# Folded attention output, a mixture entry batch by batch, and a layers' entry in closed form, with idle products placed anew

## The chip, the cores and the metric

The program runs on one core of a Trainium2 chip. The metric is the time of one execution on the device in microseconds (us). TensorE is called PE here, its weight loads PEld, VectorE DVE, ScalarE ACT, GpSimd POOL and SyncE SP. PEclk is the TensorE clock that was granted: 1.00 is 2.4 GHz, 0.50 is 1.2 GHz.

## What is computed

Two batches go through a token stage (an image tokenizer of two linear-attention layers), an attention stage, a mixture of 8 experts, eight softmax-attention layers and a second mixture. The stages that the change touches, cut to what matters:

```python
h = h + attn(_layernorm(h))          # attention stage
#   q, k, v = heads of x @ w_qkv.T ; q and k each divided by their L1 norm over the tokens
#   kv = einsum('bhnd,bhne->bhde', k, v); out = einsum('bhnd,bhde->bhne', q, kv)
#   return out @ w_proj.T + b_proj
h = h + ffn(_layernorm(h))           # mixture: rms_norm, router, softmax, best 2 of 8,
#   y = sum_e p_e * (silu(x @ gate_e) * (x @ up_e)) @ down_e, returns y + residual
h = h + layers(_layernorm(h))        # eight layers: x = x + msa(layernorm(x)); x = x + mlp(layernorm(x))
```

There are 12 heads of 16 columns, 192 columns in all (two chunks of 128 and 64), and 288 tokens in each batch, kept as six tiles of 96 tokens (three of each batch). `H` is the running sum, `xn` a normalized copy, `xT` that copy turned.

## The kernel before, in words

Each engine runs a program of its own, written out by hand, and they meet at semaphores. An engine takes its instructions in the written order, so whatever stands behind a waiting instruction waits too. Nothing is scheduled by a planner, but the layers' code is written once as steps (`class Steps`), and each engine fills in its part of every step.

*Attention stage* (`attn_tensor`, `attn_scalar`, `attn_vector`). PE forms q (turned, `a_qT`) and k and v of each tile (`a_kv`, copied by ACT, L789). DVE takes |k| of each tile (L809) and the sum of |q| (L814). PE then makes, for each batch b and chunk m, the head products kv (L757) and beside them the column sums of |k| as products with one column (L760). DVE turns each into a masked and scaled block (`a_ctx`, six small instructions, L819 to L825), PE multiplies it with `a_qT` (L769), ACT copies (`a_attT`, L794), and twelve products with the projection weights (L704, two for each tile) give the output, which DVE adds to `H` (L829).

*Mixture entry* (`mix_tensor`, `mix_scalar`, `mix_pool`, `mix_vector`). When all six tiles are added, DVE takes their statistics, POOL the power (-1/2) of the variance, DVE applies it (L179), PE turns it (`turn_twice`, L889), DVE scales it into `xT` (L1103), and ACT and DVE split it into a high and a low part (L908, L914, L917). DVE also makes the low parts of the first expert's weights (L1073) and `m_in` (L179), then works through the choice of the two experts (L1051 to L1123). Only behind that stands `mid(0, 0)` (L1083), the first product of silu and up, for which the third pair of PE's products waits (L900, `product(0, 4)`).

*Layers' entry* (`begin`, `project`, `layers_vector`). After the last of the six `add`s (L1093) DVE normalizes `H` to `R` (L179), then `R` of batch 0 to `xn` (L1714), with a round over POOL for each. Then come the turn (L1473), the queries and keys (L1486), a transfer into `qk_stack`, and the first scores (L1509).

*Idle products* (`idle_products`, L320) multiply two constants, 128 x 128 by 128 columns, into a bank that is free: 17 ahead of the attention stage, 16 ahead of the mixture, 35 ahead of the layers. The profile shows two MATMULs for each float32 product, so 16 products are x32. *Presets* (L711 to L729) are ACT's writes of constants into parts of `qk_stack`, `v_ext`, `probs` and others, which the layers need.

## Time and profile before

| | us |
|---|---|
| median of 3 runs | 1131.12 (1123.57 to 1131.49) |
| the profiled execution | 1134.68 |
| its span | 1132.9 |
| mean granted TensorE clock | 0.969 |
| PE busy | 1038.0 (92%) |
| DVE busy | 722.1 (64%) |
| ACT busy | 544.8 (48%) |
| POOL busy | 82.2 (7%) |

A busy engine is one with an instruction in it; a PE that runs at half its clock is busy too. So the busy share tells little here, and the times at which a stage's steps follow each other tell more. Times within the trace count from the start of the span.

### The profile page before, as it was taken

To read this page: it belongs to the slowest core of one execution; us is meant where nothing else is said; L and a number is where in the kernel's file an instruction comes from. 1 tells how busy PE (TensorE), PEld (TensorE's weight loads), DVE (VectorE), ACT (ScalarE), POOL (GpSimd) and SP (SyncE) were. 2 spreads that over 40 slices of the span, in tenths; PEclk is the share of its full clock that TensorE was granted. 3 is DMA by queue.
4 is the path that set the end of the run, shared out by engine and by line. 5 is a ranking of instruction groups with operands and counts; after the bars stand their busy time and mean duration, and the time that the engine had idled before them with its cause. 6 is when DMAs were issued, how large, how long until landed. Compare 5 with 4: busy or idle time off the path is not lost.

```text
span 1132.9 us, 19854 instructions
## 1 busy us (share of the span) xinstructions
PE 1038.0 (92%) x7215; PEld 812.9 (72%) x7215; DVE 722.1 (64%) x1749; ACT 544.8 (48%) x960; POOL 82.2 (7%) x136
## 2 busy tenths in 40 slices
PE   6988999999799999999999999999999998899998
PEld 3767579998456756766766766766666765799997
DVE  0876468676756666666665666666666665387775
ACT  0453564441255355356356356455445545575552
POOL 1001010000000010010100100100100000100000
PEclk9999969999599999999999999999999999999999
DMA  9300012321121031031031031031031030323200
GB/s 343 93 1 1 1 39 78 94 61 50 48 59 43 7 102 42 6 102 47 0 102 47 0 102 47 0 102 47 0 102 47 0 92 1 113 78 99 63 8 16
DMA packets 36943, 64.77 MB, mean 57 GB/s; under 512 B 7224, under 2 KB 22880, under 8 KB 36128
## 3 DMA queue, kind: packets, MB, share of 16 engines
q1 hardware_dynamic: 36896, 64.13, 20.0%
q8 instruction: 31, 0.51, 0.2%
q14 instruction: 16, 0.13, 0.0%
HBM read 41.78 MB, written 0.44 MB: 37 GB/s over the span
## 4 chain that ended last, share of the span: by engine, by line
PE 75%; DVE 12%; ACT 6%; issue 5%; DMA 1%; POOL 0%; ACTq 0%; SPq 0%; DVEq 0%
PE bank L704 11%; PE bank L900 10%; PE bank L1585 9%; PE bank L1536 8%; PE bank L1550 6%; PE bank L1509 5%; PE bank L968 3%; PE bank L2094 3%; ACT probs L1637 3%; PE bank L1486 2%; PE bank L1473 2%; DVE minus_max L1753 2%; PE bank L1557 2%; PE bank L328 1%; PE bank L2095 1%
## 5 line engine op out<-in xcount | busy, mean ns | idle before, releaser
L1753 DVE TENSOR_REDUCE minus_max<-bank 96x2 fp32r<-96x576 f32 x288 | 211.6, 749 | 73.7 <-PE bank L1509 71.7
L1637 ACT ACTIVATE probs<-bank 96x576 f32<-96x576 f32 x288 | 170.4, 642 | 58.9 <-PE bank L1536 54.6
L1509 PE MATMUL bank<-qk_stack 127*96 127x288 f32 x576 | 163.2, 370 | 10.3 <-DVE minus_max L1753 8.0
L1536 PE MATMUL bank<-qk_stack 128*96 128x288 f32 x576 | 121.5, 323 | 24.8 <-ACT probs L1637 23.5
L1536 PEld LDWEIGHTS bank<-qk_stack 128*96 128x96 f32 x576 | 74.7, 164 | 85.4 <-ACT probs L1637 77.2
L1509 PEld LDWEIGHTS bank<-qk_stack 127*96 127x96 f32 x576 | 86.2, 169 | 48.4 <-DVE minus_max L1753 27.3
L704 PE MATMUL bank<-xT,w 128*128 128x288 f32 x384 | 114.0, 423 | 6.8 <-ACT xT L1610 6.8
L1585 PE MATMUL bank<-w,hidT 128*96 128x192 f32 x576 | 110.1, 328 | 0.7 <-ACT hidT L1644 0.7
L1550 PE MATMUL bank<-probs,v_ext 128*32 128x288 f32 x1152 | 100.6, 421 | 2.3 <-ACT probs L1637 0.4
L1585 PEld LDWEIGHTS bank<-w,hidT 128*96 128x96 f32 x576 | 89.2, 163 | 4.0 <-issue 2.8
L1644 ACT ACTIVATE hidT<-bank,m_cols 128x288 f32<-128x288 f32 x96 | 48.1, 502 | 84.4 <-PE bank L704 84.4
L704 PEld LDWEIGHTS bank<-xT,w 128*128 128x128 f32 x384 | 69.8, 196 | 22.7 <-issue 6.8
L1610 ACT ACTIVATE xT<-bank,m_cols 128x288 f32<-128x288 f32 (+1 forms) x32 | 17.1, 584 | 99.2 <-PE bank L1473 99.2
L900 PE MATMUL bank<-xA_parts,gate_up_parts 128*128 128x288 f32 x288 | 56.9, 308 | 2.7 <-DVE gate_up_parts L1073 1.5
L1630 ACT ACTIVATE shift_rows<-bank 6x288 fp32r<-6x288 f32 x32 | 12.5, 392 | 88.7 <-PE bank L1520 88.7
L2207 ACT ACTIVATE mid<-bank,b_cols 128x576 f32<-128x576 f32 (+1 forms) x49 | 31.9, 666 | 40.2 <-PE bank L900 40.0
L2269 DVE TENSOR_TENSOR hid_low<-mid,hid_high 128x576 fp32r<-128x576 f32 (+1 forms) x61 | 37.0, 628 | 21.7 <-ACT hid_high L2187 21.3
L1678 POOL TENSOR_TENSOR veps<-mv,eps 128x3 f32<-128x3 f32 x32 | 6.3, 196 | 592.0 <-DVE mv L1708 592.0
L900 PEld LDWEIGHTS bank<-xA_parts,gate_up_parts 128*128 128x128 f32 x288 | 45.9, 198 | 3.1 <-issue 1.6
L1740 DVE SCALAR_TENSOR_TENSOR qk_parts<-bank,p_cols,qk_parts 96x288 fp32r<-96x288 f32 x64 | 30.2, 509 | 27.4 <-ACT qk_parts L1625 27.4
L1550 PEld LDWEIGHTS bank<-probs,v_ext 128*32 128x32 f32 x1152 | 22.7, 108 | 31.0 <-ACT probs L1637 13.5
L1714 DVE TENSOR_SCALAR xn<-R,mv,rstd 96x192 f32<-96x192 f32 x96 | 30.6, 372 | 21.2 <-POOL rstd L1680 21.2
(327 smaller groups left out, 1928.1 us busy)
## 6 DMA issues: line engine op xcount, KB each, us to landing
qk_stack<-qk_parts SPq DMA_DIRECT2D x96, 216.0 KB, 3.6
w<-in_w SPq DMA_DIRECT2D x12, 576.0 KB, 5.0
w<-in_w_a SPq DMA_DIRECT2D x12, 384.0 KB, 4.3
patches<-in_patches SPq DMA_DIRECT2D x4, 1024.0 KB, 10.0
gate_up_w<-in_gate_up_a SPq DMA_DIRECT2D x8, 384.0 KB, 3.2
gate_up_w<-in_gate_up_b SPq DMA_DIRECT2D x16, 192.0 KB, 3.8
w<-in_w_b SPq DMA_DIRECT2D x16, 192.0 KB, 4.5
down_w<-in_down SPq DMA_DIRECT2D x8, 288.0 KB, 2.8
```

The lines of the kernel that those rows point to most:

```text
L704: last = nc.tensor.matmul(out_ap, lhs(c), rhs(c), start=(c == 0), stop=(c == 1))
L900: last = nc.tensor.matmul(out_ap, w, x, start=(k == 0), stop=(k == len(passes) - 1))
L968: last = nc.tensor.matmul(bank[0:TILE, 6 + i % 2, 0:D], hid_of(e)[:, x * F1C + c, b, tokens], down_of(e)[:, w, c, :], start=(c == 0 and x ...
L1509: last = nc.tensor.matmul(bank[0:TILE, 2 * (u % 2) + r, 0:TOK], qk_stack[0:SHIFT_ROW, b, 2 * g + r, 0, j * TILE:(j + 1) * TILE], qk_stack[ ...
L1536: last = nc.tensor.matmul(bank[0:TILE, 2 * (u % 2) + r, 0:TOK], qk_stack[:, b, 2 * g + r, 1, t * TILE:(t + 1) * TILE], qk_stack[:, b, 2 * ...
L1550: last = nc.tensor.matmul(bank[32 * r:32 * r + 32, 4 + quad % 2, 0:TOK], v_ext[:, b * NT + t, 4 * quad + r, :], probs[:, (2 * k + r // 2) ...
L1585: last = nc.tensor.matmul(bank[0:TILE, SIDE + j % 2, 0:D], hidT[:, c, j * TILE:(j + 1) * TILE], w2[:, c, :], start=(c == 0), stop=(c == ML ...
L1637: nc.scalar.activation(probs[0:TILE, u % 4, :, :], bank[0:TILE, 2 * (u % 2):2 * (u % 2) + 2, 0:TOK], ACT.Exp, scale=float(DH) ** -0.5).the ...
L1644: nc.scalar.activation(hidT[:, m, :], bank[:, SIDE + m % 2, 0:TOK], ACT.Gelu, bias=m_cols[:, M_B1 + m:M_B1 + m + 1]).then_inc(gelu_ready[b ...
L1753: nc.vector.tensor_reduce(minus_max[:, j, 2 * g:2 * g + 2], bank[0:TILE, 2 * (u % 2):2 * (u % 2) + 2, 0:TOK], AX.X, ALU.max, negate=True). ...
L2094: nc.tensor.matmul(to, high, parts[:, :, c, :], start=(c == 0), stop=False)
L2269: nc.vector.tensor_tensor(hid2_low[:, m, b, :], mid2[:, m, b, :], hid2_high[:, m, b, :].bitcast(F32), ALU.subtract).then_inc(hid2_lo, 1)
```

## The change

Three entries are written anew, and the idle products around them.

1. *Attention.* The mask and the projection are folded: PE forms kv with the sides exchanged (`a_ctxT`), DVE only masks it, PE multiplies it with the projection weights (four products of 192 columns), and ACT scales the result by the reciprocal of the two L1 norms while it copies it (`a_fold`). The twelve output products then take `a_qT` straight. The sums of |k| stand together behind all kv products. The outputs go to six banks (`ATTN_OUT`). The high parts of the first expert's weights and their low parts move up into this stage, for which a tensor `a_below` moves the stage's tensors out of their way.
2. *Mixture entry.* Statistics, power, application, turn, router products, split and the first three products are done for batch 0, then for batch 1, and the adds of the attention's output are woven into them.
3. *Presets.* Five of ACT's presets move into experts 1 to 5, each behind `weights_high` and ahead of `gate(e, 1)`.
4. *Layers' entry.* The first layer's normalized input of batch 0 is formed from `H` at once: the variance of a normalized row follows from the row's own, v / (v + eps), so `xn` needs one statistic and one power of v (1 + eps) + eps^2. It is begun while the last tiles of the mixture are added. `R` is filled in later, between other steps.
5. *Idle products.* 4, 4, 10, 4 and 3 in the attention stage and the mixture entry where 16 stood, and 3 where 35 stood ahead of the layers.

```diff
@@ attn_tensor
+                pe.wait_ge(tv_copied, T_SUM + (b + 1) * NT)
...
-                    for j in range(NT):
-                        last = nc.tensor.matmul(bank[0:n, 2 * b + m, 256:257], a_kabs[:, b * NT + j, m * 128:m * 128 + n],
+            pe.wait_ge(a_kabs_ready, TILES)
+            for m in range(2):
+                n = CH[m]
+                for b in range(B):
                     for j in range(NT):
-                        last = nc.tensor.matmul(bank[0:n, 2 * b + m, 256:257], a_kabs[:, b * NT + j, m * 128:m * 128 + n],
+                        last = nc.tensor.matmul(bank[0:n, SUMS + m, b:b + 1], a_kabs[:, b * NT + j, m * 128:m * 128 + n],
...
+            idle_products(4, 4)
...
-                    nc.tensor.matmul(bank[0:n, 4 + b * 2 + m, 0:TOK], a_ctx[0:n, b, m, 0:n], a_qT[0:n, m, b, :],
-                                     start=True, stop=True).then_inc(a_att_done, 1)
+                    nc.tensor.matmul(bank[0:n, 2 * b + m, 0:D], a_ctxT[0:n, b, m, 0:n], a_proj_w[0:n, m, :],
+                                     start=True, stop=True).then_inc(tfold_done, 1)
+            idle_products(4, 4)
             for i in range(TILES):
...
+                pe.wait_ge(tfold_ready, T_LAYERS * B + 2 * (b + 1))
+                two_chunks(bank[0:TILE, ATTN_OUT[i], 0:D], lambda c: a_qT[0:CH[c], c, b, j * TILE:(j + 1) * TILE],
+                           lambda c: a_fold[0:CH[c], b, c, :]).then_inc(tproj_done, 1)
@@ attn_scalar
-            stack_preset(1, 0)
+            weights_high(act, 0, False)
+            weights_high(act, 0, True)
...
+                    nc.scalar.activation(a_fold[0:CH[m], b, m, :], bank[0:CH[m], 2 * b + m, 0:D], ACT.Identity,
+                                         scale=a_rec[0:CH[m], m, b:b + 1]).then_inc(tfold_ready, 1)
@@ mix_tensor
-            idle_products(4, 16)
-            turn_twice(pe, NORM_M)
...
+            idle_products(2, 10)
+            for b in range(B):
+                turn_twice(pe, NORM_M, b)
+                if b == 0:
+                    idle_products(2, 4)
...
+                if b == 0:
+                    idle_products(2, 3)
+                pe.wait_ge(x_lo, 2 * (b + 1))
+                for u in range(3):
+                    product(0, u, (b,))
@@ mix_scalar
+                if e in (1, 2):
+                    stack_preset(1, e - 1)
+                elif e in (3, 4, 5):
+                    rest_preset(act, e - 3)
                 gate(e, 1)
@@ mix_vector
+            weights_low(0, False, 0)
+            weights_low(0, False, 1)
+            add_projected(dve, 0)
...
+            entry_var(0, entry_in(2))
+            add_projected(dve, 3)
+            add_projected(dve, 4)
+            dve.wait_ge(pool_step, NORM_M + 1)
+            entry_apply(0)
+            entry_in(3)
+            entry_in(4)
+            add_projected(dve, 5)
+            entry_var(1, entry_in(5))
+            entry_turned(0)
+            dve.wait_ge(rstd_ready, NORM_M + 1)
+            entry_apply(1)
             input_low(dve, 0)
...
+            entry_turned(1)
+            input_low(dve, 1)
@@ layers_tensor, layers_pool, layers_vector
-            idle_products(0, 35)
+            idle_products(0, 3)
...
+                def entry_norm(self):
+                    dve.wait_ge(l_rstd[0], 1)
+                    for i in range(NT):
+                        nc.vector.tensor_scalar(xn[:, i, :], H[:, i, :], mv[0:TILE, i, 0:1], rstd[0:TILE, i:i + 1],
+                                                ALU.subtract, ALU.mult).then_inc(l_normed[0], 1)
```

PE, from the last kv products of the attention stage to the end of the stage, before:

```order
L757 MATMUL bank<-a_kv 128x128 x3
L760 MATMUL bank<-ones,a_kabs 128x1 x3
L757 MATMUL bank<-a_kv 64x64 x3
L760 MATMUL bank<-ones,a_kabs 64x1 x3
L769 MATMUL bank<-a_qT,a_ctx 128x288
L769 MATMUL bank<-a_qT,a_ctx 64x288
L769 MATMUL bank<-a_qT,a_ctx 128x288
L769 MATMUL bank<-a_qT,a_ctx 64x288
L704 MATMUL bank<-a_proj_w,a_attT 96x192 x12
L320 MATMUL bank<-ones,ident 128x128 x16
```

The same place now (L705 is `two_chunks`, which was L704):

```order
L762 MATMUL bank<-a_kv 128x128 x3
L762 MATMUL bank<-a_kv 64x64 x3
L770 MATMUL bank<-ones,a_kabs 128x1 x6
L770 MATMUL bank<-ones,a_kabs 64x1 x6
L320 MATMUL bank<-ones,ident 128x128 x4
L778 MATMUL bank<-a_proj_w,a_ctxT 128x192
L778 MATMUL bank<-a_proj_w,a_ctxT 64x192
L778 MATMUL bank<-a_proj_w,a_ctxT 128x192
L778 MATMUL bank<-a_proj_w,a_ctxT 64x192
L320 MATMUL bank<-ones,ident 128x128 x4
L705 MATMUL bank<-a_fold,a_qT 96x192 x12
L320 MATMUL bank<-ones,ident 128x128 x10
```

The twelve sums have moved together behind all the kv products, the four middle products have 192 columns for 288, and eight idle products stand ahead of the outputs.

PE at the mixture entry now, up to the second batch's turn (L914 is `turn_twice`, L925 `five_passes`); before, both batches' turns stood together, then all twelve router products:

```order
L914 MATMUL bank<-ident,xn 128x96 x3
L914 MATMUL bank<-ident,xn 64x96 x6
L320 MATMUL bank<-ones,ident 128x128 x4
L705 MATMUL bank<-router_w,xT 96x8 x6
L320 MATMUL bank<-ones,ident 128x128 x3
L925 MATMUL bank<-xA_parts,gate_up_parts 128x288 x3
L925 MATMUL bank<-xB_parts,gate_up_parts 128x288 x2
L925 MATMUL bank<-xA_parts,gate_up_parts 128x288 x3
L925 MATMUL bank<-xB_parts,gate_up_parts 128x288 x2
L925 MATMUL bank<-xA_parts,gate_up_parts 128x288 x3
L925 MATMUL bank<-xB_parts,gate_up_parts 128x288 x2
L914 MATMUL bank<-ident,xn 128x96 x3
```

Batch 1's turn has moved behind batch 0's first fifteen products, so that batch 1's whole entry stands behind them.

DVE at the layers' entry, from the last adds to the first layer's input, before and then now:

```order
L1093 SCALAR_TENSOR_TENSOR H<-bank,m_prob,H 96x192 [waits down_done] x6
L1822 CAST ident_r<-ident 96x96 [waits m_added]
L159 BN_STATS stats<-H 96x6 x6
L161 MEMSET carrier 1x1 [waits link]
L164 BN_AGGR mv<-stats 96x2 x6
L179 TENSOR_SCALAR R<-H,mv,rstd 96x192 [waits rstd_ready]
L179 TENSOR_SCALAR R<-H,mv,rstd 96x192 x5
L1704 BN_STATS stats<-R 96x6 [waits normed]
L1704 BN_STATS stats<-R 96x6 x2
L1706 MEMSET carrier 1x1 [waits link]
L1708 BN_AGGR mv<-stats 96x2 x3
L1714 TENSOR_SCALAR xn<-R,mv,rstd 96x192 [waits l_rstd0]
```

```order
L1249 TENSOR_SCALAR veps<-mv 128x3 [waits l_var0]
L1128 SCALAR_TENSOR_TENSOR H<-bank,m_prob,H 96x192 [waits down_done] x2
L1232 BN_STATS stats<-H 96x6 [waits m_added] x3
L1236 MEMSET carrier 1x1 [waits link]
L1238 BN_AGGR mv<-stats 96x2 x3
L1927 CAST ident_r<-ident 96x96
L1796 TENSOR_SCALAR xn<-H,mv,rstd 96x192 [waits l_rstd0]
```

Batch 0's statistics stand ahead of the last two adds, and between the last add and `xn` there are three statistics and one aggregation where two rounds over POOL were.

## Rows read from the trace of the kernel before

**Rows 1.** the page: the clock granted to TensorE in 40 equal slices
```profile
PEclk9999969999599999999999999999999999999999
```

**Rows 2.** stretches: us, busy (x) PE, PEld, DVE, ACT, POOL, PEclk, DMA
```profile
131.00:137.30 6.30, 5.99 (x54) 5.02 (x53) 4.98 (x24) 4.27 (x4) 0.00 (x0) 1.00 0.00 0
137.50:154.40 16.90, 16.81 (x49) 9.51 (x48) 5.12 (x24) 14.75 (x14) 1.32 (x1) 0.50 0.00 0
161.40:168.00 6.60, 5.08 (x22) 5.02 (x23) 6.19 (x16) 2.12 (x3) 2.46 (x1) 0.50 0.53 146
284.30:290.90 6.60, 4.93 (x20) 4.13 (x21) 3.53 (x8) 2.63 (x6) 0.00 (x0) 0.50 0.32 91
```

**Rows 3.** timeline, attention: start us, us, line, op [idle before <-releaser]
```profile
137.82 0.28 DVE L825 SCALAR_TENSOR_TENSOR a_ctx<-bank,a_rec,head 64x64 f32<-64x64 f32 x1
...
139.30 10.67 PE L704 MATMUL bank<-a_proj_w,a_attT 128*96 128x192 f32 x24
```

**Rows 4.** groups by line, 131 to 172 us: busy us, mean ns, idle before
```profile
L757 PE MATMUL bank<-a_kv 96*128 96x128 f32 (+1 forms) x24 | 2.9, 257 | 0.0
L760 PE MATMUL bank<-ones,a_kabs 96*128 96x1 f32 (+1 forms) x24 | 2.4, 214 | 0.0
L320 PE MATMUL bank<-ones,ident 128*128 128x128 f32 x32 | 6.0, 373 | 0.0
L889 PE MATMUL bank<-ident,xn 96*64 96x96 f32 (+1 forms) x36 | 2.9, 263 | 0.0
L704 PE MATMUL bank<-router_w,xT 128*96 128x8 f32 x24 | 2.3, 234 | 0.7 <-DVE xT L1103 0.7
```

**Rows 5.** timeline, full clock; last row the chain of waits
```profile
108.59 2.57 PE L434 MATMUL bank<-t_head_w,xT 128*96 128x192 f32 x12
...
273.04 8.00 PE L320 MATMUL bank<-ones,ident 128*128 128x128 f32 x70
...
183.96 6.14 PE bank L900 x46
```

**Rows 6.** timeline, mixture entry
```profile
163.64 1.82 DVE L179 TENSOR_SCALAR m_in<-H,mv,rstd 96x192 f32<-96x192 f32 x6
...
165.54 2.64 POOL L1047 TENSOR_TENSOR H<-H,m_in 96x1152 f32<-96x1152 f32 x1 [7.72 <-DVE m_in L179]
166.58 1.67 DVE L1060 TENSOR_TENSOR m_p<-m_work,m_two 96x48 f32<-96x48 f32 x1
...
170.89 0.76 DVE L1083 TENSOR_TENSOR siluT<-siluT,bank 128x576 f32<-128x576 f32 x1
```

**Rows 7.** timeline of ACT: three presets, and a silu of the second expert
```profile
141.66 3.07 ACT L711 ACTIVATE qk_stack<-ones 128x3456 fp32r<-128x3456 f32 x1
...
145.95 2.12 ACT L724 ACTIVATE v_ext<-ones 32x2304 f32<-32x2304 f32 x1
...
149.12 1.14 ACT L728 ACTIVATE pT_parts<-ones 32x1152 fp32r<-32x1152 f32 x1
...
185.35 0.65 ACT L1012 ACTIVATE siluT<-bank 128x576 f32<-128x576 f32 x1 [3.40 <-PE bank L900]
```

**Rows 8.** timeline, layers' entry
```profile
273.24 0.41 DVE L1093 SCALAR_TENSOR_TENSOR H<-bank,m_prob,H 96x192 f32<-96x192 f32 x1 [0.40 <-PE bank L968]
...
273.69 0.20 DVE L1822 CAST ident_r<-ident 96x96 fp32r<-96x96 f32 x1
273.81 1.65 DVE L159 BATCH_NORM_STATS2 stats<-H 96x6 f32<-96x192 f32 x6
...
275.60 0.41 DVE L164 BATCH_NORM_AGGREGATE mv<-stats 96x2 f32<-96x6 f32 x5
...
281.16 0.85 POOL L1680 TENSOR_TENSOR rstd<-veps,minus_half 128x3 f32<-128x3 f32 x1
282.05 0.95 DVE L1714 TENSOR_SCALAR xn<-R,mv,rstd 96x192 f32<-96x192 f32 x3 [1.24 <-POOL rstd L1680]
...
292.37 0.77 PE L1509 MATMUL bank<-qk_stack 127*96 127x288 f32 x4 [0.90 <-DMA qk_stack<-qk_parts]
```

More of the change, by code:

```diff
@@ L732, in attn_tensor @@
+            last.then_inc(presets, 1)
         def attn_tensor(pe):
@@ L935, in mix_tensor, with product @@
         def mix_tensor(pe):
-            def product(e, u):
+            def product(e, u, batches=range(B)):
                 m, up = divmod(u, 2)
@@ L1256, in load_mlp @@
             def load_mlp(self, n): pass
-        def project(s, b, n):
-            s.norm(b, n, 0)
-            s.apply(b, n, 0)
-            if b == 0:
-                s.weight_parts(n)
-            s.turn(b, n, 0)
-            s.input_parts(b, n)
-            for u in range(QK_UNITS):
-                s.query(b, n, u)
-                s.split(b, n, u)
-            for c in range(2):
-                s.stack(b, n, c)
-            for j in range(NT):
-                s.values(b, n, j)
         def mlp(s, b, n, closing=False):
@@ L1361, in begin @@
         def begin(s):
-            project(s, 0, 0)
+            s.entry_norm()
+            s.weight_parts(0)
+            s.turn(0, 0, 0)
+            s.input_parts(0, 0)
+            s.entry_residual(0)
+            for c in range(2):
+                for u in (2 * c, 2 * c + 1):
+                    s.query(0, 0, u)
+                    s.split(0, 0, u)
+                s.stack(0, 0, c)
+            for j in range(NT):
+                s.values(0, 0, j)
+            s.entry_residual(1)
             half(s, 0, 0, None, 0)
```

279 lines of the change are left out of this document (162 added, 117 removed).

## The prediction

> **What bounds the kernel now.** I read the page's line of the granted clock first. It is at 9 nearly everywhere, with a 5 and a 6 next to each other in the stretch of the attention stage and the mixture entry [rows 1]. The windows by stretch then give the places: the clock is at 0.50 (1.2 GHz) from 137.5 to 154.4, again from 161.4 to 168.0, and at the layers' entry from 284.3, while PE counts as busy for 16.81 of 16.90 us in the first of them [rows 2]. So busy time does not tell what these stretches cost; I follow the chain of work by the timeline instead. There are three links.
>
> First, the attention stage: the chain of small DVE instructions that masks and scales ends at 137.82 + 0.28 = 138.10, and the 24 MATMULs of the twelve output products take 10.67 us from 139.30, to 149.97, at half clock [rows 3]. Second, the mixture entry: from 149.97 to the first product of silu and up at 170.89 are 20.9 us [rows 3, 6]; what PE does in between (products at 163 to 170) waits for nothing that the change could spare, since that DVE instruction is what PE's fifth set of products waits for. Third, the layers' entry: the last add of the mixture starts at 273.24, `xn` at 282.05, the first scores at 292.37 [rows 8]. The experts between are PE's dense products at full clock, and neither they nor the layers behind lose or gain an instruction of PE.
>
> **The change part by part.** The sum is made against the profiled execution, 1134.68 us (its span is 1132.9, so 1.8 us lie around it), which is 3.56 us over the median of the runs shown. Each term is a shift of the chain's next fixed point.
>
> *Attention, up to the last output product.* kv and |k| sums cost PE 2.9 and 2.4 us [rows 4], now without a wait between them: from 131.0 to 136.4. Four idle products are eight MATMULs at 8.00/70 = 0.114 us [rows 5], 0.9 us, to 137.3. DVE's masks and the reciprocals are ready by then: two masks a batch of 0.3 us behind the last |k|, and three small steps behind each chunk's sums. Four folding products of 192 columns are eight MATMULs at 2.57/12 = 0.214 us [rows 5], 1.7 us, and four idle ones 0.9 us, to 139.9; ACT's four scaled copies, smaller than those that they replace, fit beside these. The outputs are 24 MATMULs, so 5.1 us at full clock, to 145.0. At half clock the same pieces take 10.67 us for the outputs [rows 3], twice 1.7 and twice 0.9 for the rest: 137.3 + 3.4 + 1.8 + 10.7 = 153.2. These are the bounds; before it was 149.97.
>
> Which clock is granted is what I can't read off. In the trace the clock fell at 137.4, behind 6 us of kv products, one-column sums and short products in which PE counted as busy (5.99 of 6.30 [rows 2]); it fell again before 161.4, behind the router's 24 MATMULs, 2.3 us of PE [rows 4]. It stayed at 0.50 through 10.67 us of output products, and was back at 154.4, 4.4 us into the idle ones [rows 2, 3]. The change sets the same work before the same place and puts its twelve sums together (2.4 us), so I take it that the clock falls near 137 as before; then come two blocks of the idle products behind which it came back, 1.8 us each at half clock, so I take it that it returns around the start or within the first half of the outputs. I take the end at 149.0, the middle of the two bounds: **-1.0 us**.
>
> *Mixture entry, from the last output product (T) to that silu product.* PE: ten idle products 20 x 0.114 = 2.3; half of the turn's 36 MATMULs, 1.5 [rows 4]; four idle 0.9; half of the router's 24 MATMULs, 1.2 [rows 4]; three idle 0.7; fifteen products at 6.14/46 = 0.133 us each, 2.0 [rows 5]; the second turn 1.5. That is T + 10.1. Batch 0's statistics, its power and application lie under the outputs, batch 1's (some 4 us on DVE and POOL behind the last add) under PE's first 6 us. Behind PE's second turn come the scaling of the second chunk, ACT's high and DVE's low part, 0.3 + 0.6 + 0.1 + 0.4 + 0.1 + 0.5 = 2.0 us from neighbours of [rows 6], the six `m_in` 1.8 us, and the unchanged choice of experts, from 163.64 + 1.82 = 165.46 to 170.89, 5.4 us [rows 6]. T + 19.3, where it was T + 20.9: **-1.6 us**. The low parts of the weights, 2.0 us on DVE, which stood on this chain, now lie in the gaps between output products; if these gaps close at full clock, DVE has some 12 us of work in the 10.1 us of PE's chain plus the 5 us of outputs, so they are still covered.
>
> *Behind it.* PE waits for that product from about 159 on with only one set of products in between (some 4 us idle), where before it came to it from 7 us of dense products at 0.50 and then 1.00. So the clock should be low for the next 3 to 5 us, in which PE has the work of two sets and the next expert's first; half of it is hidden in DVE's waits. Bounds 0 and +3: **+1.3 us**.
>
> *Presets.* They leave a place where ACT is not waited for (beside the half-speed outputs) and stand in front of a silu in five experts. There ACT idles 3.40 us before the silu in the second expert [rows 7], and 3.4 again in each that follows. The five presets are 3.07 twice, 2.12 + 1.14 = 3.3, and two smaller ones [rows 7]. They fit, with 0.1 us to spare at the least: **0**, at worst 0.1 to 0.5 us in each expert.
>
> *Layers' entry.* Before: last add at 273.24, `xn` at 282.05. Now batch 0's statistics and aggregation stand ahead of the last two adds (of 0.41 us), and POOL's power of three columns, 0.85 us, runs beside these. The last add ends at about 273.8 for 273.65, since batch 0's part delays it a little. Then come three statistics, half of 1.65 us, an aggregation of three and its wait, some 0.45 (five took 0.41), and the cast, 0.2 [rows 8]: `xn` starts at 275.3, 1.5 us behind the last add's end where it was 8.4 us: 282.05 - 275.3 = **-6.7 us**. Everything up to the first scores (10.3 us, [rows 8]) follows at the same distances. `R` for batch 0 (0.9 us, half of the 1.82 that the same six instructions take for `m_in` [rows 6]) stands between the low input parts and the first query's low part, where DVE waited over a microsecond; for batch 1 it stands behind the values, where DVE waited for the transfer. Bounds -5.5 and -7: the lower gain if both were late. The 35 idle products ended at 273.04 + 8.00 = 281.04 [rows 5], and with them the clock was at 0.50 from 284.3 [rows 2], before the queries. With three PE falls idle at 274.0, a little earlier against `xn` than before (1.3 us before it, then 1.0); I expect the same fall and no price.
>
> By the Trainium skill (TensorE: Matmul & The Clock Gate, Part 1), throttled is the clock's default and activity releases it, so taking 32 idle products out of a gap should cost clock. The trace agrees in kind (0.50 from 284.3 [rows 2], behind a gap), but with the products in place as well, so by rule and by trace the sum is the same only because the old ones ended too early; were it to fall 3 us sooner, the turn ahead of the queries, under 1 us, would double.
>
> By the Trainium skill (GPSIMD Engine Reference, 1. Specifications), GpSimd's path to SBUF is shared with VectorE, which suffers with two SBUF inputs. The one case in these rows agrees: `m_p` of 48 columns took 1.67 us beside POOL's 2.64 us addition [rows 6]. At the layers' entry POOL's second power (1.3 us) now runs beside such a DVE instruction, the low parts of the first layer's weights; by the rule up to 1 us of the -6.7 would be lost. I leave it out of the sum and in the bounds.
>
> Sum: -1.0 - 1.6 + 1.3 + 0 - 6.7 = **-8.0 us**. That is 1126.7 for the profiled execution, and less 3.56 for the median: **1123.1 us**.
>
> **The rivals.** *The clock is held through the outputs.* Then T is 145.0, another 4.0 us less: 1119.1. For it: the stage now has eight idle products between the sums and the outputs, where it had none. Against it: 2.4 us of one-column sums in one piece.
>
> *The clock stays at half through all outputs, and comes back in the ten idle products* (as it did before in sixteen). T is 153.2, 4.2 us over the main case, and the ten idle products cost 1 us more: 5.2 over 1123.1, so 1128.3. For it: through 10.67 us of outputs it was not back [rows 3].
>
> *The end on the other side:* the clock comes back only behind batch 0's products. Then T is 153.2, and PE's 10.1 us behind it take some 10 more: the silu product stands at 153.2 + 19.3 + 10.1 = 182.6 where it was 170.9, +11.7; with +1.3 and -6.7 that is +6.3, so 1137.4. It makes the kernel slower once the silu product stands later than 170.9 + 6.7 - 1.3 = 176.3. For it: turns and router products, behind which it fell before 161.4, stand between the idle ones; against it: ten idle products in a row stand first.
>
> *Presets late:* if ACT's idle time in the experts is taken up by 0.5 us too much five times, 1125.6.
>
> **How the numbers follow.** Main case 0.45, clock held 0.27, half through the outputs 0.15, slower 0.05, presets late 0.08. The main case goes from 1119 to 1127 by its own bounds. The range goes from 1115, the clock held, the term behind the entry at its lower bound of 0 (-1.3 us) and the fastest of the runs of before a few us under their median, to 1131, the second rival and the layers' gain at -5.5; some 2 in 10 is left out, the slower rival and the tails. A difference of 1% (11.3 us) is about what a measurement of this kernel can tell from none. Faster by over 1% means below 1119.8: most of the clock-held case and the low end of the main one, 0.30. Slower by over 1% is above 1142.4: 0.04, as even the last rival is short of it. The rest, 0.66, is within 1%.
>
> **What would show it.** In the changed kernel's trace: the last output product ends between 145 and 153 (I say 149), with the clock back before it; the silu product stands 19.3 us behind it; `xn` of the layers starts about 1.5 us behind the last add's end, where it was 8.4 us; each silu behind a preset still waits for PE. The forecast is wrong if the clock never falls near 137, if the distance from the last output to the silu product is over 21 us, or if the layers' first scores don't come 6 to 7 us closer to the mixture's last add.

## The result, and the profile after

| | before | after |
|---|---|---|
| median, 20 runs each | 1129.76 us (1123.35 to 1137.62) | 1123.60 us (1117.92 to 1133.20) |
| ratio | 1 | 0.9936, 95% interval 0.9913 to 0.9959 |
| profiled execution | 1134.68 us | 1128.86 us |
| mean granted clock of that execution | 0.969 | 0.966 |

The kernel is 0.64% faster, 7.2 us with an interval of 4.6 to 9.8. The forecast was 8.0 us, and 1123.1 us for the median. By the bound that the forecast set itself, 1%, this is the case "within 1%". The medians differ by 6.2 us: the forecast's 1123.1 was counted from the 1131.12 of three runs, and twenty gave 1129.76.

Where did it come from? First the page's line of the clock in the kernel after, which answers to [rows 1]:

```profile
PEclk9999889998699999999999999999999999899999
```

A digit stands for 28 us. Before, the 6 was attention and mixture entry (141.6 to 169.9 us) and the 5 the layers' entry (283.2 to 311.5); they are not next to each other, as the prediction's first sentences had it, which read both as the former (no term rests on that). Now the first is an 8 and the second a 6, but there is an 8 ahead of each as well (112.7 to 140.9, most of it in code that was not changed, and 253.6 to 281.8), and one far behind, from 958 to 986, in the layers. The windows by stretch say where the clock was low; their columns are those of [rows 2], and the five rows behind the dots are for a comparison further down:

```profile
108.60:112.00 3.40, 3.40 (x10) 1.67 (x9) 1.69 (x7) 0.00 (x0) 0.00 (x0) 0.52 0.00 0
118.90:125.60 6.70, 5.83 (x12) 3.49 (x13) 2.81 (x5) 0.65 (x1) 0.00 (x0) 0.50 0.00 0
139.50:142.80 3.30, 3.30 (x14) 2.55 (x13) 1.58 (x7) 0.42 (x1) 0.00 (x0) 0.50 0.00 0
142.90:162.90 20.00, 19.38 (x150) 15.29 (x150) 12.34 (x42) 4.51 (x9) 3.58 (x4) 1.00 0.22 55
163.50:173.50 10.00, 7.97 (x32) 7.28 (x31) 9.17 (x26) 4.82 (x7) 2.62 (x1) 0.50 0.03 7
276.80:283.40 6.60, 5.32 (x24) 4.36 (x22) 3.97 (x12) 1.98 (x4) 0.00 (x0) 0.55 0.50 131
...
108.00:114.00 6.00, 6.00 (x31) 4.10 (x30) 4.05 (x13) 1.64 (x1) 0.00 (x0) 0.72 0.00 0
...
118.00:126.00 8.00, 7.00 (x18) 4.05 (x19) 3.98 (x9) 1.06 (x2) 0.00 (x0) 0.57 0.00 0
126.00:138.00 12.00, 12.00 (x58) 7.21 (x57) 3.61 (x11) 5.50 (x9) 0.00 (x0) 1.00 0.01 1
138.00:144.00 6.00, 6.00 (x37) 4.55 (x36) 2.15 (x10) 1.23 (x3) 0.00 (x0) 0.72 0.00 0
144.00:150.00 6.00, 6.00 (x30) 3.48 (x30) 3.48 (x15) 1.93 (x4) 0.53 (x1) 1.00 0.13 24
```

Two of these rows are of places that the change does not touch (108.6 and 118.9), and they cost this execution time that the profiled one of before did not pay. From 139.5 the clock is low for 3.3 us where it was low for 16.9 [rows 2], and then it is full for 20 us, through outputs, turn, router and batch 0's products. From 163.5 it is low for 10 us, while DVE chooses the experts. So the spans of two profiles (1132.9 and 1127.1) can't be compared as wholes, and I compare the distances between fixed points. They are read from the timeline, of which these rows of the kernel after answer to [rows 3], [rows 6] and [rows 8] (start us, us, engine, line, operation):

```profile
134.71 2.68 PE L762 MATMUL bank<-a_kv 96*128 96x128 f32 x24
137.32 2.32 PE L770 MATMUL bank<-ones,a_kabs 96*128 96x1 f32 x24
...
139.57 2.08 PE L320 MATMUL bank<-ones,ident 128*128 128x128 f32 x8
...
144.96 5.92 PE L705 MATMUL bank<-a_fold,a_qT 128*96 128x192 f32 x24
...
150.81 2.50 PE L320 MATMUL bank<-ones,ident 128*128 128x128 f32 x20
...
164.14 2.62 POOL L1082 TENSOR_TENSOR H<-H,m_in 96x1152 f32<-96x1152 f32 x1 [6.07 <-DVE m_in L179]
...
165.18 1.64 DVE L1095 TENSOR_TENSOR m_p<-m_work,m_two 96x48 f32<-96x48 f32 x1
...
169.46 0.75 DVE L1118 TENSOR_TENSOR siluT<-siluT,bank 128x576 f32<-128x576 f32 x1
...
222.85 0.65 ACT L1045 ACTIVATE siluT<-bank 128x576 f32<-128x576 f32 x1 [0.21 <-PE bank L925]
...
271.37 0.88 DVE L1128 SCALAR_TENSOR_TENSOR H<-bank,m_prob,H 96x192 f32<-96x192 f32 x2
...
272.17 0.86 DVE L1232 BATCH_NORM_STATS2 stats<-H 96x6 f32<-96x192 f32 x3
...
273.39 0.95 DVE L1796 TENSOR_SCALAR xn<-H,mv,rstd 96x192 f32<-96x192 f32 x3
...
274.26 0.55 DVE L1832 TENSOR_TENSOR qk_w_parts<-l_qkv_w,qk_w_parts 128x384 fp32r<-128x384 f32 x1
274.42 0.45 POOL L170 TENSOR_TENSOR veps<-mv,eps 128x6 f32<-128x6 f32 x1 [2.03 <-DVE xn L1796]
...
283.76 0.77 PE L1595 MATMUL bank<-qk_stack 127*96 127x288 f32 x4 [0.72 <-DMA qk_stack<-qk_parts]
```

(The rows from 164.14, 165.18, 222.85, 274.26 and 274.42 are for later.) The outputs take 5.92 us for 10.67, and the last add (it starts at 271.37 + 0.88 - 0.41 = 271.84) is 1.55 us ahead of `xn` where it was 8.81. In the table, T is the end of the last output product, "silu" the start of the product of silu and up that [rows 6] end with, "exp" the start of ACT's first exponentials of the first layer. Besides before and after it has the traces of all the experiments below, so that it can be used there; "full" says whether the outputs ran at full clock (5.92 us), at half (10.5 to 10.7) or in part.

| kernel | to first kv | kv to T | outputs | T to silu | silu to last add | add to xn | xn to scores | scores to exp | exp to end |
|---|---|---|---|---|---|---|---|---|---|
| before | 131.02 | 18.95 | half | 20.92 | 102.35 | 8.81 | 10.32 | 17.36 | 823.17 |
| before, again (z1) | 134.59 | 19.52 | half | 21.46 | 102.36 | 8.80 | 10.35 | 17.15 | 826.47 |
| 3 idle, not 35, in before (x6) | 131.70 | 20.24 | half | 20.71 | 102.29 | 8.79 | 10.53 | 17.72 | 817.82 |
| layers' entry alone (x2) | 131.78 | 20.30 | half | 20.63 | 102.34 | 1.56 | 10.32 | 17.42 | 826.25 |
| **after** | 134.71 | 16.17 | full | 18.58 | 102.38 | 1.55 | 10.37 | 17.22 | 826.12 |
| attention and mixture alone (x1) | 133.20 | 21.06 | half | 19.80 | 102.32 | 8.81 | 9.62 | 17.72 | 822.77 |
| no idle products (x3) | 132.00 | 17.28 | half | 19.83 | 102.38 | 1.56 | 10.53 | 17.32 | 819.70 |
| 35 idle products (x4) | 132.03 | 14.61 | full | 18.58 | 102.35 | 1.56 | 14.96 | 17.95 | 817.66 |
| 8 idle products (x5) | 131.34 | 14.61 | full | 19.17 | 103.42 | 1.56 | 9.59 | 17.96 | 818.95 |
| 15 more in the mixture (g1) | 131.10 | 21.06 | half | 19.82 | 102.33 | 1.56 | 10.55 | 17.79 | 820.89 |
| 21 more in the layers (g2) | 134.61 | 16.17 | full | 18.58 | 102.28 | 1.56 | 9.63 | 17.14 | 821.33 |
| sums over tiles on DVE (g4) | 131.66 | 13.25 | full | 18.58 | 103.31 | 1.56 | 9.91 | 17.79 | 821.24 |
| 8, and 21 more (v1) | 133.13 | 21.07 | half | 19.40 | 103.43 | 1.56 | 9.67 | 16.76 | 822.88 |
| the same with g4's sums (v2) | 130.66 | 13.26 | full | 19.54 | 102.69 | 1.55 | 9.84 | 17.21 | 822.85 |

Two columns are steady to a tenth of a microsecond and move only where code was changed: silu to last add (but for four traces), and add to `xn`. The first and the last column differ by 4 and 9 us between traces whose code is the same there. One profile of each kernel can't show a gain of a few microseconds in the sum; it can in a column that is steady.

### The profile page after: what moved, and what is told of

It is laid out like the page before. It is cut to its first block, busy times and chain, and to the rows that moved or that the text cites. A ratio compares the mean times of both kernels' runs of the same rounds, so it can differ in the third digit from the quotient of the medians.

```text
span 1127.1 us, 19751 instructions
## 1 busy us (share of the span) xinstructions
PE 1034.3 (92%) x7169; PEld 808.9 (72%) x7169; DVE 719.4 (64%) x1736; ACT 544.5 (48%) x960; POOL 82.7 (7%) x136
## 4 chain that ended last, share of the span: by engine, by line
PE 77%; DVE 11%; ACT 6%; issue 4%; DMA 1%; ACTq 0%; POOL 0%; SPq 0%; DVEq 0%
PE bank L705 11%; PE bank L925 11%; PE bank L1671 9%; PE bank L1622 8%; PE bank L1636 6%; PE bank L1595 5%; PE bank L993 4%; PE bank L2196 3%; ACT probs L1723 3%; PE bank L1572 2%; PE bank L1559 2%; DVE minus_max L1858 2%; PE bank L1643 2%; PE bank L2197 1%; PE bank L328 1%
## 5 line engine op out<-in xcount | busy, mean ns | idle before, releaser
L705 PE MATMUL bank<-xT,w 128*128 128x288 f32 x384 | 116.5, 430 | 6.7 <-ACT xT L1696 6.7
L705 PEld LDWEIGHTS bank<-xT,w 128*128 128x128 f32 x384 | 71.3, 200 | 23.4 <-issue 6.8
L925 PE MATMUL bank<-xA_parts,gate_up_parts 128*128 128x288 f32 x288 | 58.0, 312 | 2.4 <-ACT siluT L1045 1.2
L925 PEld LDWEIGHTS bank<-xA_parts,gate_up_parts 128*128 128x128 f32 x288 | 46.5, 201 | 3.2 <-ACT siluT L1045 1.6
L1883 DVE TENSOR_TENSOR R<-R,bank 96x192 f32<-96x192 f32 x48 | 16.8, 351 | 43.9 <-PE bank L1671 43.9
```

What stands on the lines that cost most here:

```text
L705: last = nc.tensor.matmul(out_ap, lhs(c), rhs(c), start=(c == 0), stop=(c == 1))
L925: last = nc.tensor.matmul(out_ap, w, x, start=(k == 0), stop=(k == len(passes) - 1))
```

## The experiments

Times of a kernel are ratios to the kernel before, which ran between them on the same chip. x1 to x4 share one chip and its runs of the kernel before, x5, x6, g1 and g2 a second, and z1, g4, v1 and v2 a third. Each interval holds for its own ratio; where two kernels are compared by their ratios, both intervals count.

**x1: attention, mixture entry and presets alone.** From `add(E1 - 1, i)` on, code and idle products are those of before:

```diff
-            idle_products(0, 3)
+            idle_products(0, 35)
...
-            s.entry_norm()
+            project(s, 0, 0)
```

> The changed attention stage, mixture entry and presets, with the layers' entry of the kernel before and its 35 idle products. By my working this part gives -1.0 - 1.6 + 1.3 = -1.3 us, ratio 0.999 to the kernel before (1129.8 us). By the two traces laid side by side from the first kv product on (-2.8 us to the last output product, -2.3 us from there to the first product of silu and up, 0 behind it) it gives -5.1 us, ratio 0.9955. Third theory: the profiled execution of before was an unlucky one in this very place, so the usual gain is smaller than the traces show: 0.997 or above. In this kernel's trace the last add to the layers' xn must take 8.8 us again, else the layers' part isn't separate.

Measured: 1.0002 (0.9970 to 1.0033), so 0.2 us slower, with 3.5 us to either side. Its timeline:

```profile
133.20 2.68 PE L762 MATMUL bank<-a_kv 96*128 96x128 f32 x24
...
141.84 2.07 PE L320 MATMUL bank<-ones,ident 128*128 128x128 f32 x8
143.70 10.56 PE L705 MATMUL bank<-a_fold,a_qT 128*96 128x192 f32 x24
154.20 3.71 PE L320 MATMUL bank<-ones,ident 128*128 128x128 f32 x20
...
174.06 0.76 DVE L1118 TENSOR_TENSOR siluT<-siluT,bank 128x576 f32<-128x576 f32 x1
```

Here the outputs ran at half clock to the end, and the ten idle products took 3.71 us for 2.50: the second rival of the prediction. From the first kv product to silu it took 40.86 us, the kernel before 39.87. The same instructions took 34.75 us in the profile of after. So what the two traces had suggested (-5.1 us) is not what this part is worth on average; over twelve, this part by itself lies between 3.4 us faster and 3.7 us slower. Of the three theories the second (0.9955) is out. The first (0.999) and the third (0.997 or above) both lie in the interval, but the reason that the third gave does not hold: from kv to silu the profiled execution of before (39.87) was the quickest of four, which the table has at 40.93 to 40.98 otherwise. It was the trace of after that was one of the short ones.

**x2: the layers' entry alone.** The kernel before with part 4 of the change and 3 idle products:

```diff
-            idle_products(0, 35)
+            idle_products(0, 3)
...
-            project(s, 0, 0)
+            s.entry_norm()
```

> The kernel before with the layers' entry alone changed (closed form, statistics ahead of the last adds, 3 idle products for 35). My working: -6.7 us, ratio 0.994. By the traces: -7.3 us, 0.9935. Rival: part of it is given back further on, because the clock falls earlier or the first layer's scores wait for another thing: then the distance from xn to the first exponentials grows over 27.7 us and the ratio is 0.997 or more. If both parts add up, this ratio and that of the entry alone multiply to about that of the whole change, 0.9936.

Measured: 0.9925 (0.9891 to 0.9959), 8.5 us faster, with 3.8 to either side.

```profile
274.57 0.89 DVE L1099 SCALAR_TENSOR_TENSOR H<-bank,m_prob,H 96x192 f32<-96x192 f32 x2
...
276.61 0.95 DVE L1731 TENSOR_SCALAR xn<-H,mv,rstd 96x192 f32<-96x192 f32 x3
...
286.93 0.77 PE L1530 MATMUL bank<-qk_stack 127*96 127x288 f32 x4 [0.84 <-DMA qk_stack<-qk_parts]
```

The last add starts at 275.05, `xn` 1.56 us behind it, the first scores 10.32 behind that, as before. Scores to exponentials are 17.42 us for 17.36: nothing is given back. This part alone is enough for the gain; with x1 it makes 1.0002 x 0.9925 = 0.9927, for 0.9936 of both.

**x3: no idle products in attention and mixture entry.**

```diff
-            idle_products(4, 4)
...
-            idle_products(4, 4)
...
-            idle_products(2, 10)
...
-                if b == 0:
-                    idle_products(2, 4)
...
-                if b == 0:
-                    idle_products(2, 3)
```

> The changed kernel without its 25 idle products in attention and mixture entry. If these hold or bring back the clock, PE is at half clock through the outputs and batch 0's products, as my two slower cases say: the distance from the first kv product to the first product of silu and up grows from 34.75 us to about 40, ratio to before 0.998 to 1.004. If they are only padding (batch 1's chain on DVE sets the end, and the clock would be back without them), that distance falls by up to 2 us, and the ratio is 0.992 or lower.

Measured: 0.9931 (0.9902 to 0.9960), no different from the changed kernel. Its clock and its outputs, by windows and then by the timeline:

```profile
139.50:159.00 19.50, 18.88 (x72) 13.02 (x72) 10.01 (x35) 2.22 (x4) 3.58 (x4) 0.50 0.19 56
```

```profile
136.83 2.05 PE L777 MATMUL bank<-a_proj_w,a_ctxT 128*128 128x192 f32 x8
138.81 10.47 PE L705 MATMUL bank<-a_fold,a_qT 128*96 128x192 f32 x24
```

Both theories are half right. Without them the clock was low for the whole 19.5 us, through outputs, turn, router and products, and over its 12 runs the mean granted clock was 0.9656, in the changed kernel 0.9712 over 20. But the distance from kv to silu was 37.11 us all the same, since PE has that much less to do. Within what the two ratios can tell (some 4 us to either side), the 25 idle products pay their own price, and no more.

**x4: 35 idle products ahead of the layers again.**

```diff
-            idle_products(0, 3)
+            idle_products(0, 35)
```

> The changed kernel with 35 idle products ahead of the layers where it has 3. They end 8.0 us behind the last product, 2.3 + 8.0 us behind the last add begins minus 1.6, that is about 6 us behind xn: PE's turn of the layers' entry (1.5 us behind xn) waits for them, so first scores come some 5 us later, ratio 0.998. My working held them for worth nothing at their old count; what they could give back is clock in the queries and the first scores (3.4 us of the entry at half clock, about 1.7 us). Rival: they hold the clock into the first layer and cost nothing net, ratio 0.994.

Measured: 0.9966 (0.9941 to 0.9991), 3.4 us less than the changed kernel's gain; the two intervals overlap, and it is the trace that shows the loss, 4.6 us at the layers' entry.

```profile
140.72 5.92 PE L705 MATMUL bank<-a_fold,a_qT 128*96 128x192 f32 x24
...
267.37 8.00 PE L320 MATMUL bank<-ones,ident 128*128 128x128 f32 x70
...
269.13 0.95 DVE L1796 TENSOR_SCALAR xn<-H,mv,rstd 96x192 f32<-96x192 f32 x3
...
275.21 0.66 PE L1559 MATMUL bank<-ident,xn 96*96 96x96 f32 x6
```

The turn, which `xn` was ready for at 269.4, stands behind the 35 and begins at 275.21; the scores come 14.96 us behind `xn` for 10.37. They had to go with the new entry, and did. (In this execution the clock was at 1.00 from 132 to 162, all the way through attention and mixture entry: kv to silu took 33.19 us, the least with all the idle products in and the sums of |k| as they are.)

**x5: the 8 idle products ahead of the outputs kept, the 17 of the mixture entry left out.** Of the diff of x3 only the last three calls.

> The changed kernel with the eight idle products ahead of its attention outputs kept and the 17 of the mixture entry left out. With none at all the time was that of the changed kernel (ratio to before 0.9931 for 0.9936), 4.8 us less work at full clock and some 6 us more at a half. Theory 1, the eight are what can keep the clock through the outputs and the 17 only delay PE (3.9 us at full clock): ratio 0.990, 3 to 4 us under the changed kernel, and the last output product to the first product of silu and up takes about 16 us for 18.6. Theory 2, the 17 hold the clock behind the outputs: then that distance stays at 18 to 20 us as with none, at half clock, and the ratio is 0.993.

Measured: 0.9903 (0.9868 to 0.9937), median 1120.50. The ratio is that of theory 1, its distance is not: T to silu is 19.17 us, for the 16 that it said. The outputs ran at full clock (140.03, 5.92 us, in its timeline), behind them the clock was low from 148.25 to 155 and again from 158.5 to 162 and from 165.25 to 172.25. So the 17 hold the clock there. Without them silu comes no earlier behind T (19.17 for 18.58), and the last add 1.1 us later behind silu. The ratio is 3.7 us better than the changed kernel's, which the two intervals can't tell from nothing.

**x6: the kernel before with 3 idle products for 35.**

```diff
-            idle_products(0, 35)
+            idle_products(0, 3)
```

> The kernel before with 3 idle products for 35 ahead of the layers and nothing else changed. My working held the 32 for worth nothing: ratio 1.000, last add to xn 8.8 us and on to the first scores 10.3 us, clock at 0.50 from some point before the queries. Rival by the rule that idle time costs clock: the clock falls before the layers' turn (it is 0.50 from 284.3 in the kernel before), the six MATMULs of the turn and the queries take twice as long, ratio 1.001 to 1.003.

Measured: 1.0011 (0.9976 to 1.0045). The turn took 1.17 us for 0.86 and the scores' first row 1.28 for 0.77; the mean clock of its 12 runs is 0.9657, of 35 runs of before 0.9688. So the 32 did give clock in the old entry, where they fill a wait of PE (it idles 8.66 us ahead of the turn without them), and it was worth nothing that can be measured: the layers' entry waits for DVE, POOL and the transfer.

**g1: 15 idle products more where PE waits in the mixture entry.**

```diff
+                idle_products(1 if b else 2, 4)
...
+                idle_products(6 if b else 2, 3)
...
+                    if e == 0 and u in (3, 4):
+                        idle_products(6, 4)
```

> The changed kernel with 15 idle products more where PE waits in the mixture entry: 4 behind batch 1's turn, 3 behind its router, 4 each ahead of the fourth and the fifth products. In the trace of the changed kernel PE waits there 0.62, 0, 1.23 and 0.79 us. If the low clock from 162 to 174 comes of these waits and the short products between them, it is gone or shorter: up to 5.1 us of clock, of which PE's chain sees half, ratio to before 0.990 to 0.992. Rival: DVE's choice of experts sets the pace there whatever PE's clock is (as silu to last add is 102.3 us with the clock low for 1.7 to 5.1 us), so nothing is won and 0.7 to 1 us lost: 0.994 to 0.995.

Measured: 0.9953 (0.9914 to 0.9991), near the rival's number, though the interval reaches to the other's. The trace decides for the rival. The clock did as hoped, by the windows of its trace:

```profile
156.00:174.00 18.00, 16.55 (x152) 15.74 (x151) 13.79 (x38) 6.55 (x10) 4.52 (x3) 1.00 0.07 17
```

It is at 1.00 where the changed kernel had 0.50 for 10 us, and silu to last add is 102.33 us, as it was. DVE's choice of experts sets that pace. A low clock under such a wait costs nothing.

**g2: 21 idle products more in PE's waits of the layers' entry.** (The expectation counts 20; the calls below add 6, 6, 4 and 5, and the trace has 42 MATMULs of them more.)

```diff
-            idle_products(0, 3)
+            idle_products(0, 9)
...
+                    if isinstance(n, int) and n == 0 and b == 0 and not second:
+                        idle_products(0, 6)
...
+                    if isinstance(n, int) and n == 0 and b == 0 and u in (1, 3):
+                        idle_products(0, 2)
...
+                    if isinstance(n, int) and n == 0 and b == 0:
+                        idle_products(0, 3 if j == NT - 1 else 1)
```

> The changed kernel with 20 idle products more in PE's waits of the layers' entry: 9 for 3 ahead of the turn, 6 behind it, 2 behind the second and the fourth query, 1, 1 and 3 behind the values. In the changed kernel the clock is low from 276 to 284 and from 286 to 308, 13.6 us of clock together. If idle PE is why, the first piece goes (queries 1.76 and 1.73 us each fall to about 0.9) and xn to first scores is 9 us for 10.37; ratio 0.991 to 0.992. Rival: queries wait for DVE and ACT and the transfer anyway, and the scores' waits bring the clock down: ratio 0.993 to 0.994, first scores no earlier.

Measured: 0.9913 (0.9879 to 0.9947). By windows and by the timeline:

```profile
274.00:286.00 12.00, 9.51 (x69) 7.73 (x68) 9.72 (x23) 2.68 (x6) 1.77 (x2) 1.00 0.47 112
```

```profile
276.20 1.04 PE L1574 MATMUL bank<-pT_parts,qk_w_parts 128*96 128x288 f32 x6 [0.26 <-DVE pT_parts L1844]
...
282.83 0.77 PE L1601 MATMUL bank<-qk_stack 127*96 127x288 f32 x4 [0.55 <-DMA qk_stack<-qk_parts]
```

The first low stretch of the layers is gone, a query takes 1.04 us for 1.76, and the scores come 9.63 us behind `xn` for 10.37: 0.7 us, where idle products fill waits alone. The ratio's interval takes in the changed kernel's.

**z1: the kernel before again**, nothing changed, for a second trace.

> The kernel before once more, for a second trace. Measured so far from the first kv product to the last output product: 18.95, 20.30 and 20.24 us in three traces of the old attention stage; 16.17, 21.06, 14.61, 21.06, 14.61 and 16.17 in six of the new one with its eight idle products. Theory 1, the old stage always takes about 19 to 20.3 us, so the new one wins some 2.5 us on average: this trace shows 18.9 to 20.4. Theory 2, the old stage has short cases too, which these three traces missed, and that is why the kernel with the new entries alone is no faster (ratio 1.0002): this trace may show 15 to 18. In either case the end differs from 1132.9 by the clock of other places.

Its execution took 1142.43 us, the span 1140.7. Theory 1: kv to T is 19.52 us. The execution is longer than all 20 runs of before in the result (1137.62 at most), so its distance from the trace of after is not the kernels' usual one; what it can show is in which places two executions part. Its windows, in the bounds of the last five rows of the windows of the kernel after:

```profile
108.00:114.00 6.00, 6.00 (x32) 4.10 (x31) 4.12 (x13) 1.71 (x1) 0.00 (x0) 0.72 0.00 0
...
118.00:126.00 8.00, 7.01 (x19) 4.04 (x20) 2.83 (x6) 0.99 (x2) 0.00 (x0) 0.57 0.00 0
126.00:138.00 12.00, 12.00 (x64) 7.63 (x62) 4.29 (x14) 6.29 (x8) 0.00 (x0) 1.00 0.01 1
138.00:144.00 6.00, 6.00 (x24) 2.65 (x24) 3.14 (x19) 1.92 (x6) 0.00 (x0) 0.60 0.00 0
144.00:150.00 6.00, 6.00 (x15) 2.74 (x14) 1.05 (x3) 6.00 (x5) 0.00 (x0) 0.50 0.00 0
```

Up to 138 the two executions had the same clock in every stretch (0.72, 0.57, 1.00), so here a single pair can be compared as a whole. The spans differ by 1140.7 - 1127.1 = 13.6 us, and the columns say where: 3.35 up to T, 2.88 to silu, 7.25 at the layers' entry, -0.1 in all the rest but for -0.12 before and 0.35 at the end. x2 against x4 is a second pair that matches (the clock low at 70 to 74 and nowhere else before attention): kv to silu 40.93 and 33.19. Before against g1 is a third (no low stretch): 39.87 and 40.88, g1 being 1.01 us slower. So the new attention and mixture wins 6.2 and 7.7 us in two cases and loses 1.0 in the third, with the same instructions but for g1's added idle products.

The clock with which an execution arrives doesn't settle it, though. x5 and g1 have the same code up to T, and both were at full clock from 40 us on; these are x5's windows and then g1's:

```profile
40.00:137.00 97.00, 88.00 (x562) 69.66 (x561) 62.50 (x179) 44.59 (x86) 8.70 (x18) 1.00 0.00 1
137.00:140.00 3.00, 3.00 (x19) 1.99 (x19) 0.75 (x2) 2.09 (x5) 0.00 (x0) 1.00 0.00 0
40.00:137.00 97.00, 88.01 (x564) 69.80 (x563) 62.50 (x180) 44.38 (x86) 8.69 (x18) 1.00 0.00 1
137.00:140.00 3.00, 3.00 (x10) 1.36 (x10) 0.51 (x2) 1.42 (x4) 0.00 (x0) 0.60 0.00 0
```

From 137 on the one stays at full clock and the other falls, and kv to T is 14.61 and 21.06 us. (x5 had one low stretch long before, from 32.25 to 35.5, and g1 none.) On the other hand, traces with the same low stretches ahead of this part repeat to 0.01 us: after and g2 16.17 both, x1 and v1 21.06 and 21.07. No run tells what decides.

**g4: |k| summed over its three tiles by DVE.**

```diff
-                nc.vector.scalar_tensor_tensor(a_kabs[:, i, :], a_kv[:, i, 0:D], -1.0, a_kv[:, i, 0:D],
-                                               ALU.mult, ALU.max).then_inc(a_kabs_ready, 1)
+                nc.vector.tensor_reduce(a_kabs[:, b, :], a_kv[:, b * NT:(b + 1) * NT, 0:D].rearrange("p j d -> p d j"), AX.X, ALU.add,
+                                        apply_absolute_value=True).then_inc(a_kabs_ready, 1)
```

PE's sums then read one row of columns for each batch, without the loop over its three tiles.

> The changed kernel, with |k| summed over its three tiles by one DVE instruction for each batch instead of taken tile by tile, so that the column sums are 8 MATMULs for 24. They took 2.3 us, now 0.8: 1.5 us less in front of the fold, and a stretch of one-column products that is a third as long. If that stretch is what brings the clock down near 138, the outputs run at full clock in every trace (kv to last output product 13.1 us) and the mean gain is 1.5 + some 3 us: ratio 0.990. If the clock falls anyway, it is 1.5 us alone: 0.992 to 0.9925. Rival: DVE's longer instruction behind the last copy (0.75 us for 0.35) makes the sums wait, nothing gained: 0.9935.

Measured: 0.9932 (0.9899 to 0.9964), median 1121.51. The sums of the timeline:

```profile
134.27 0.93 PE L769 MATMUL bank<-ones,a_kabs 96*128 96x1 f32 x8
...
138.99 5.92 PE L705 MATMUL bank<-a_fold,a_qT 128*96 128x192 f32 x24
```

The place did what was expected of it: 0.93 us for 2.3, DVE's longer instruction makes nothing wait, the outputs are at full clock in both traces that have the edit (g4, v2), and kv to T is 13.25 us. For full clock in every trace the expectation had 0.990, which is inside the interval, as is 0.9936; so the ratio shows no gain, and 1.5 us is less than it can show.

**v1: the edits of x5 and g2 together; v2: with that of g4 as well.**

> Both edits that have measured best, together: the 17 idle products of the mixture entry left out (0.9903 alone, for 0.9936) and 20 more in PE's waits of the layers' entry (0.9913 alone). They lie in different stages and so should add: 0.9903 x 0.9913 / 0.9936 = 0.988, some 13.5 us under the kernel before. Rival: both measured low by chance, then each is worth 1 us and the ratio is 0.991.

> The same with |k| summed over the tiles on DVE as well. If that is worth 1.5 us or more by itself, it is 1.5 us or more here, ratio 0.987 or lower. Rival: with fewer products between the kv products and the outputs PE waits for DVE's masks and reciprocals (ACT's copies need them), and this ratio is that of the kernel without it.

Measured: v1 0.9964 (0.9929 to 0.9998), v2 0.9928 (0.9903 to 0.9952). v1 is the clearest miss of the series: 0.988 was expected, and both its edits had measured well alone. Even the rival's 0.991 is outside its interval, so that x5 and g2 had been measured low by chance is likely, but the 1 us that it left to each is not seen either. v2 misses as well, 0.987 or lower being expected. Neither beats the changed kernel beyond the intervals. What v2 has is a narrow spread: its 12 runs lie between 1119.03 and 1122.90 (median 1120.65), those of v1 between 1117.99 and 1132.73.

## Why the prediction was right

The sign and the size were right (8.0 us forecast, 7.2 measured), and so was the term that carries them. The median's near hit (1123.60 for 1123.1) owes something to luck, as the section on the result says. The smaller terms came out right partly by luck too, and here they are by the prediction's own steps.

*Layers' entry, -6.7.* Shown. x2 has it alone: 8.81 - 1.56 = 7.25 us in the trace, 8.5 +- 3.8 in time. The working was short by 0.5 us in three small places: the first statistic starts at 272.17, before the last add ends at 272.25; from the last statistic's end (273.03) to `xn` (273.39) it is 0.36 us for 0.65, as the cast overlaps; and the last add came 0.03 us later behind silu for 0.15. "The same fall and no price" with 3 idle products is confirmed by 10.37 us for 10.32, and x4 shows that keeping 35 would have cost 4.6 us in that place.

*Attention, T at 149.0 between bounds of 145.0 and 153.2, -1.0.* In the prediction's clock, whose kv products begin at 131.02, these are 14.0, 18.0 and 22.2 us. Measured in the seven traces with the new stage and its eight idle products (after, x1, x4, x5, g1, g2, v1): 14.61 twice, 16.17 twice, 21.06 twice, 21.07; mean 17.8. Four traces of the old one: 18.95 to 20.30, mean 19.8. The bounds held, though outputs at full clock take 5.92 us where the sum had 5.1, and the mean is 0.2 us from the value taken; the gain is 1.9 us for 1.0, since the 18.95 of before was the lowest of four. (Both would stay within 0.1 us without the long execution z1.) What was wrong is "the clock falls near 137 as before" as a rule: in two of the seven (x4, x5) the outputs ran without any fall, in two (after, g2) it was low for 3.3 us only. The middle between two bounds was a fair mean, but no single case looks like it.

*Mixture entry, T to silu 19.3 for 20.9, -1.6.* 18.58 in the traces where the clock was full behind T, 19.80 in x1 where it was not; the four old ones took 20.63 to 21.46, mean 20.9. Against the mean 18.9 of after, x1, x4 and g2 that is -2.0 for -1.6. The chain behind PE's second turn (scaling and the two parts) took 1.56 us for the 2.0 of the sum.

*Behind it, +1.3.* The step that failed. "PE has the work of two sets and the next expert's first" at half clock was right as to the clock (0.50 from 163.5 to 173.5), but in the changed kernel silu to last add took 102.38 us for 102.35. DVE's chain covers it. There the low stretch ends 4 us behind silu; in x5, v1 and g4, where it ends 6 to 7 us behind it, 1.0 to 1.1 us are seen, so bounds of 0 and +3 were wide enough and only the value was off. g1 turned the clock up there and gained nothing.

*Presets, 0, "with 0.1 us to spare at the least".* Shown: each silu behind a preset still waits for PE, the tightest for 0.21 us (the row at 222.85), and silu to last add is the same with old and new places.

*The rules of the Trainium skill.* By the Trainium skill (TensorE: Matmul & The Clock Gate, Part 1) activity releases the throttle. x3 and x6 agree in kind: 0.50 for 19.5 us once the idle products are out, and a mean clock of 0.9657 for 0.9688. But x1 was at 0.50 from 139.75 to 156.75 with them in, and in both x3 and x6 the clock lost and the work removed cancelled in the time. By the Trainium skill (GPSIMD Engine Reference, 1. Specifications) VectorE suffers beside GpSimd with two SBUF inputs. The "up to 1 us" at the layers' entry did not come, and the timeline of the kernel after has both cases. Beside POOL's addition of 1152 columns (from 164.14) a product of 48 took 1.64 us. Beside POOL's instruction of six columns (from 274.42) one of 384 took 0.55, as it did in the kernel before without a neighbour; it was POOL's that took longer, 0.45 us where it was 0.20 before:

```profile
276.08 0.20 POOL L170 TENSOR_TENSOR veps<-mv,eps 128x6 f32<-128x6 f32 x1 [107.90 <-DVE mv L164]
...
282.92 0.55 DVE L1727 TENSOR_TENSOR qk_w_parts<-l_qkv_w,qk_w_parts 128x384 fp32r<-128x384 f32 x1
```

*The rivals.* "Clock held" (0.27) is x4 and x5, "half through the outputs" (0.15) is x1, g1 and v1: single executions went each way, and the median is a mixture. The slower rival was not seen.

What stays open: the traces, term by term, add up to about -11 us (T -1.9 and mixture entry -2.0 by the means above, behind it 0, layers -7.25), the time says -7.2 +- 2.6. x1 says +0.2 +- 3.5 for what the traces put at -4, so beyond the layers' entry no gain is shown, and the near hit of the total is no evidence for the small terms. The matching pairs (-6.2, -7.7, +1.0) say that this part goes differently from execution to execution, x5 and g1 that the clock on arrival doesn't settle how, and none of them how often each case comes. Telling would take many profiles of both kernels.

## What to carry to other kernels

Compare two profiles by the distances between fixed points, and as wholes only where their clock was the same up to the change. What paid for certain is a shorter chain of small steps between engines (7.25 us here by a formula that spares one round of statistics and POOL, the same in every trace); what depends on the clock has to be measured over many runs. Here idle products that filled a wait cost nothing (g2), those that stood in PE's chain paid about their own price (x3), and a full clock was worth nothing where another engine set the pace (g1).

## What the runs showed of the hardware that was not expected

The same instructions, in an unchanged place, ran at half clock in one execution and at full in another (the outputs of x5 and g1, behind the same code and about 100 us of full clock in both, took 5.92 and 10.56 us): the token stage's end took until 131.0 us in one trace and 134.7 in another, and the end from the first exponentials on took 817.7 to 826.5 us. Most of a kernel's own spread goes with this: of 20 runs of the changed kernel the fastest (1117.92 us) was granted 0.976, the slowest (1133.20) 0.961, which is 27 and 44 us of clock not granted, 17 us for the 15 us between them.
